# A state-space mixer with a 64-expert gate on one core: the time steps and decays of the next batch move from VectorE to POOL

## The chip, the core and the metric

The kernel runs on one core of one Trainium2 chip. The metric is the device time of one execution in microseconds (us), median of 3 runs: 571.22 before the change (571.12 to 571.49). The engines are named as in the profile: PE (TensorE, matmuls), PEld (its weight loads), DVE (VectorE), ACT (ScalarE), POOL (GpSimd) and SP (SyncE, which issues most DMAs).

## What is computed

For 8 batches of 512 tokens with 128 features, the reference normalises x, runs a chunked state-space layer (s) and a mixture of 64 experts with a shared expert (f), and returns x + s * silu(f). The change touches the time steps dt and what is made of them:

```python
dt = jnp.clip(jax.nn.softplus(dt_raw + dt_bias), 0.0001, 0.5)
...
log_dA = A * dt_                       # A = -exp(A_log), one per head
cum = jnp.cumsum(log_dA, axis=2)
ldm = cum[:, :, :, None, :] - cum[:, :, None, :, :]
decay = jnp.exp(jnp.where(causal, ldm, -jnp.inf))
x_dt = x_ * dt_[..., None]
```

The experts that lie beside it are chosen by top 8 of 64 and weighted by normalised sigmoids (the routing):

```python
_, idx = jax.lax.top_k(biased, TOP_K)
w = jax.nn.sigmoid(sel)
w = w / (jnp.sum(w, axis=-1, keepdims=True) + 1e-08)
h = jax.nn.silu(jnp.einsum('td,edf->etf', xf, W_up))
y = jnp.einsum('etf,efd->etd', h, W_down)
```

## The kernel before

One batch is worked on as a whole: T = 512 tokens in J = 4 chunks of 128 (P), H = 4 heads. The experts are taken in NP = 32 pairs, and with the shared expert there are NQ = 33 steps of the expert loop. In step p, PE makes the up product of pair p + 3 (`up`, three passes of 512 columns, lines 1077 to 1079) into one of four PSUM banks, ACT takes its silu in place (`activate`, L729), VectorE multiplies it by the routing weights `cwb` into a ring of seven tiles `prod` (`weigh`, L1015), and PE makes the down product of it some steps later (`down`, L1246), by a table `DOWN_SLOT`. `up(p)` waits until `prod` of pair p - 4 is made, since that empties its bank.

All other work is written into this loop by hand. Two generators run beside it for each batch: `scan(b)`, the state-space layer of the batch whose experts are running, and `enter(b + 1)`, the first half of the next batch: norm, projections, time steps, routing. Each `yield` gives the step of the expert loop after which the work behind it stands on its engine; the numbers are in the tables `SLOT` and `WHEN`. Every engine executes its own list strictly in this order, so an instruction that waits holds all that stands behind it on its engine. `merge` interleaves generators by step number.

The time steps in `enter` on VectorE (`time_steps`, lines 836 to 863): from `dtu` = exp(...), which ACT made, three operations give `dts`; then `dtq`, a polynomial of six terms in `dtl` (softplus as a log series), the clamp into `dt_`, `da` = dt * A, and its split into high and low parts `da_hi`, `da_lo`, `da_pair`. All tiles are 128 x 16. Before, the whole chain stands at step 31 (`dt_rest`). Out of the parts POOL makes, for each chunk, three spread tiles of 128 x 256 (`spread_pair`, `spread_hi`, `spread_lo`, L521), at steps 32, 32, 33, 33. PE uses `da` for `cum` (L1128) at step 2 of the next batch and the spread tiles for `between` (L1140 to L1142) at steps 2 to 5; ACT makes `decay` (L699) of that.

The routing of the next batch stands on VectorE at steps 22 to 28 (lines 872 to 907); its last operation (L907) writes `sig`, which PE transposes at step 29 (L1107). ACT copies that to `cws`, SP stores it in DRAM and spreads it back as `cwb`.

The first batch has no loop before it: its `enter(0)` runs alone, in the order of the steps, then the loop starts. The last batch has no `enter`.

Of the kernel before, what the change touches and what calls it, by code (L numbers as in the profile page):

```python
# [5 lines left out]
F32 = mybir.dt.float32  # L6
F32R = mybir.dt.float32r
ALU = mybir.AluOpType
# [3 lines left out]
P = 128  # L12
# [4 lines left out]
DT_MIN, DT_MAX = 1e-4, 0.5  # L17
# [5 lines left out]
LN_ODD = (11, 9, 7, 5, 3, 1)  # L23
# [6 lines left out]
HALF_P = P // 2  # L30
# [36 lines left out]
def build(nc, x, x_t, w_proj, w_out_t, conv_w, rows, w_up, w_down, ws_up, ws_down, cw_rows, out):  # L67
    NB, T, D = x.shape
    J = T // P
    E = rows.shape[1] - 8  # L70
    H = 4
# [13 lines left out]
    with ctx:  # L85
# [6 lines left out]
        def signal(name, per):  # L92
            return Signal(sem(name), per)
# [10 lines left out]
        neg_a = sb("neg_a", [P, H])  # L104
# [70 lines left out]
        for j in range(J):  # L175
# [5 lines left out]
            if j + 2 < J:  # L181
# [11 lines left out]
        DOWN_SLOT = [2, 3, 4, 4, 6, 7, 7, 9, 11, 12, 12, 13, 15, 16, 16, 18, 19, 20, 20, 20, 24, 24, 24, 25, 26,  # L193
                     27, 30, 31, 31, 32, 33, 35, 35]

        WHEN = {"c_parts": [7], "cum": [4], "taps": [2, 3, 3, 4, 4, 5], "xc": [5, 7], "spread": [32, 32, 33, 33], "decay": [6], "stats": [12],
                "xn": [15], "xl": [16], "dt": [22], "dt_exp": [23], "dt_rest": [31], "route": [22, 23],
                "sigmoid": [23, 24, 25, 26, 27, 27, 28]}

        def slot_of(fill):  # L200
# [65 lines left out]
        tap_done = [signal(f"conv_{g}_tap_done", K - 1) for g in range(G)]  # L266
        tap0_done = signal("first_taps_done", G)
        xc_ready = signal("xc_ready", G)
        dt_step, dt_exp = signal("dt_step_done", 8 + len(LN_ODD)), signal("dt_exp_ready", 1)
# [93 lines left out]
        def first(b):  # L363
            return isinstance(b, int) and b == 0
# [111 lines left out]
        @block.gpsimd  # L476
        def _(pool):
            for s in (var_ready, rstd_ready, xw_ready, mix_ready, yg_ready, rs_ready, stated_ready,
                      c_pair_ready, s_parts_ready, spread_ready):
                s.start(pool)  # L480

            pool.memset(ident[:, :], 0.0).then_inc(s_const, 1)
# [21 lines left out]
            def enter(b):  # L504
                yield WHEN["stats"][0]

                stats_ready.wait(pool, b)
                apart(pool)
                pool.tensor_scalar(var_e[:, :], mv[:, :, 1], LN_EPS, None, ALU.add).then_inc(var_ready.sem, 1)
                var_ready.wait(pool, b)  # L510
                pool.tensor_tensor(rstd[:, :], var_e[:, :], minus_half[:, :], ALU.pow).then_inc(rstd_ready.sem, 1)
                for j in range(J):
# [281 lines left out]
        def _(dve):  # L794
            for s in (stats_ready, xn_ready, xl_ready, cum_kept, *tap_done, dt_step, biased_ready,
                      top8_ready, replaced_ready, route_step, smask_ready, xdt_ready, yint_ready, y_ready,
                      state_ready, s_kept, da_step, prod_ready,
                      fin_step, fin_read):
                s.start(dve)
            def enter(b):  # L800
# [30 lines left out]
                def time_steps():  # L831
                    yield WHEN["dt_rest"][0]

                    dt_exp.wait(dve, b)

                    dve.tensor_scalar(dtr[:, :, :], dtu[:, :, :], 2.0, 0.5, ALU.add, ALU.mult).then_inc(dt_step.sem, 1)
                    dt_step.wait(dve, b, 2)
                    dve.reciprocal(dtr[:, :, :], dtr[:, :, :]).then_inc(dt_step.sem, 1)
                    dt_step.wait(dve, b, 3)
                    dve.tensor_tensor(dts[:, :, :], dtr[:, :, :], dtu[:, :, :], ALU.mult).then_inc(dt_step.sem, 1)  # L840
                    dt_step.wait(dve, b, 4)
                    dve.scalar_tensor_tensor(dtq[:, :, :], dts[:, :, :], 0.25, dts[:, :, :], ALU.mult, ALU.mult)\
                        .then_inc(dt_step.sem, 1)
                    dt_step.wait(dve, b, 5)
                    dve.tensor_scalar(dtl[:, :, :], dtq[:, :, :], 1.0 / LN_ODD[0], None, ALU.mult).then_inc(dt_step.sem, 1)
                    for n, odd in enumerate(LN_ODD[1:]):
                        dt_step.wait(dve, b, 6 + n)
                        dve.scalar_tensor_tensor(dtl[:, :, :], dtl[:, :, :], 1.0 / odd, (dtq if odd > 1 else dts)[:, :, :],
                                                 ALU.add, ALU.mult).then_inc(dt_step.sem, 1)
                    dt_step.wait(dve, b, 6 + len(LN_ODD) - 1)  # L850
                    xdt_ready.wait_previous(dve, b)
                    dve.tensor_scalar(dt_[:, :, :], dtl[:, :, :], DT_MIN, DT_MAX, ALU.max, ALU.min).then_inc(dt_step.sem, 1)
                    dt_step.wait(dve, b, 6 + len(LN_ODD))
                    filled["cum"].wait_previous(dve, b)
                    spread_ready.wait_previous(dve, b)
                    dve.tensor_tensor(da[:, :, :], dt_[:, :, :], neg_a[:, :].unsqueeze(1).to_broadcast([P, J, H]), ALU.mult)\
                        .then_inc(da_step.sem, 1)
                    da_step.wait(dve, b, 0)
                    dve.tensor_copy(da_hi[:, :, :], da[:, :, :]).then_inc(da_step.sem, 1)
                    da_step.wait(dve, b, 1)  # L860
                    dve.tensor_tensor(da_lo[:, :, :], da[:, :, :], da_hi[:, :, :].bitcast(F32), ALU.subtract).then_inc(da_step.sem, 1)
                    dve.tensor_copy(da_pair[0:HALF_P, :, :], da[0:HALF_P, :, :]).then_inc(da_step.sem, 1)
                    dve.tensor_tensor(da_pair[HALF_P:P, :, :], da[0:HALF_P, :, :], da_hi[0:HALF_P, :, :].bitcast(F32),  # L863
                                      ALU.subtract).then_inc(da_step.sem, 1)
                    dve.sem_inc(dt_step.sem, 1)

                def route():
                    yield WHEN["route"][0]

# [46 lines left out]
            def scan(b):  # L916
# [16 lines left out]
                def chunk_inputs(j):  # L933
# [2 lines left out]
                    filled["xct"].wait(dve, b, j)  # L936
                    (filled["y"].wait(dve, b, j - 2) if j >= 2 else filled["y"].wait_previous(dve, b, J - 2 + j))
                    (xw_ready.wait(dve, b, j - 2) if j >= 2 else xw_ready.wait_previous(dve, b, J - 2 + j))
                    dve.tensor_tensor(xdt[:, q, :].rearrange("p (h n) -> p h n", h=H),  # L939
                                      bank_of("xct", j)[:, 0:DI].rearrange("p (h n) -> p h n", h=H),  # L940
                                      dt_[:, j, :].unsqueeze(2).to_broadcast([P, H, HP]), ALU.mult).then_inc(xdt_ready.sem, 1)
# [394 lines left out]
```

## Time and profile before

| | |
|---|---|
| median of 3 runs | 571.22 us (571.12 to 571.49) |
| the profiled execution | 571.41 us |
| its span in the profile | 569.6 us |
| PE busy | 557.2 us, 98% of the span |
| VectorE busy | 381.5 us, 67% |
| POOL busy | 315.2 us, 55% |
| one batch in the steady part | 68.16 to 68.17 us |

The profile is one execution; times in its rows count from the start of the span. 1.8 us of the profiled time lie outside the span. A row of the timeline gives the start, the duration, the engine, the line, the operation, the tiles (written <- read) and, in brackets, how long the engine sat idle before it and what ended that. Two operations in a row on one engine can overlap by some hundredths in the rows. The chain of waits goes back from the last instruction: at each step to what released it, or to the instruction before it on its engine; in it the matmuls stand one behind the other, so that a piece longer than its like holds a wait.

### The profile page before, as it was taken

The page shows a single profiled execution, that of the slowest core. Times are in us where ns is not written, and L with a number is a line of the kernel's source. Part 1 is how long each engine was busy: PE and PEld are TensorE (multiplying, and loading weights), DVE is VectorE, ACT ScalarE, POOL GpSimd, SP SyncE. Part 2 cuts the span into 40 slices and gives each one's busy share as a digit, 9 for nine tenths or more (in the row PEclk, how much of TensorE's full clock was granted, in tenths as well). Part 3 has the DMA queues.
Part 4 walks back from the last instruction along what each step waited for, and adds up shares of the span by engine and source line. Part 5 has one row for each costly group of instructions (what it writes and reads, how often), then busy time and mean ns, then how long its engine had stood idle before and what let it go on. Part 6 is the DMA issues. An engine that isn't in the chain of part 4 may idle for free.

```text
span 569.6 us, 8410 instructions
## 1 busy us (share of the span) xinstructions
PE 557.2 (98%) x2402; PEld 384.7 (68%) x2402; DVE 381.5 (67%) x953; ACT 304.7 (53%) x623; POOL 315.2 (55%) x434
## 2 busy tenths in 40 slices
PE   6989999999999999999999999999999999999996
PEld 5857766677566776667756777666766677566763
DVE  3897486865866658766577747677486765865543
ACT  4882465834476363753649237483465734475332
POOL 4268816386183852649434692537817386182950
PEclk9999999999999999999999999999999999999999
DMA  7463325442156323544244432543225532156320
GB/s 254 173 213 142 127 75 193 150 166 108 51 187 214 135 74 106 182 168 165 75 138 148 168 129 75 177 158 139 110 77 191 187 138 83 51 200 203 135 88 18
DMA packets 28893, 79.36 MB, mean 139 GB/s; under 512 B 3120, under 2 KB 9648, under 8 KB 28592
## 3 DMA queue, kind: packets, MB, share of 16 engines
q1 hardware_dynamic: 28128, 78.53, 39.8%
q8 instruction: 20, 0.33, 0.2%
q10 hardware_dynamic: 720, 0.30, 0.2%
q14 instruction: 25, 0.20, 0.1%
HBM read 75.67 MB, written 3.15 MB: 138 GB/s over the span
## 4 chain that ended last, share of the span: by engine, by line
PE 95%; ACT 2%; DVE 2%; issue 1%; POOL 1%; POOLq 0%; DVEq 0%; ACTq 0%
PE bank L1246 38%; PE bank L1077 13%; PE bank L1079 12%; PE bank L1078 12%; PE bank L1187 5%; PE bank L1171 2%; PE bank L1198 2%; PE bank L1155 1%; PE bank L1163 1%; PE bank L1150 1%; PE bank L1140 1%; PE bank L1277 1%; PE bank L1192 1%; PE bank L1142 1%; PE bank L1141 1%
## 5 line engine op out<-in xcount | busy, mean ns | idle before, releaser
L1246 PE MATMUL bank<-prod,dn 128*128 128x512 f32 x512 | 246.8, 592 | 0.0
L1015 DVE TENSOR_TENSOR prod<-bank,cwb 128x512 f32<-128x512 f32 x256 | 172.4, 683 | 86.8 <-ACT bank L729 79.1
L729 ACT ACTIVATE bank<-bank 128x512 f32<-128x512 f32 x264 | 146.8, 580 | 50.1 <-PE bank L1079 48.8
L1077 PE MATMUL bank<-xl,up_hi 128*128 128x512 f32 x264 | 148.2, 561 | 2.2 <-DVE prod L1015 1.8
L1246 PEld LDWEIGHTS bank<-prod,dn 128*128 128x128 f32 x512 | 95.7, 189 | 56.0 <-issue 41.2
L1079 PE MATMUL bank<-xh,up_hi 128*128 128x512 f32 x264 | 104.2, 395 | 0.0
L1078 PE MATMUL bank<-xh,up_lo 128*128 128x512 f32 x264 | 103.6, 393 | 0.0
L532 POOL TENSOR_TENSOR mix<-decay,smask 128x512 f32<-128x512 f32 x32 | 42.2, 1318 | 69.3 <-DVE smask L945 69.1
L521 POOL TENSOR_TENSOR spread_pair<-upper_pair,da_pair 128x256 fp32r<-128x256 f32 x32 | 20.0, 626 | 95.4 <-DVE da_pair L863 95.4
L1077 PEld LDWEIGHTS bank<-xl,up_hi 128*128 128x128 f32 x264 | 50.0, 189 | 28.1 <-issue 16.3
L1078 PEld LDWEIGHTS bank<-xh,up_lo 128*128 128x128 f32 x264 | 50.2, 190 | 21.8 <-issue 20.1
L1079 PEld LDWEIGHTS bank<-xh,up_hi 128*128 128x128 f32 x264 | 49.6, 188 | 11.3
L922 DVE SCALAR_TENSOR_TENSOR xc<-xraw,conv_sb,xc 128x512 f32<-128x512 f32 x48 | 46.2, 963 | 9.2 <-ACT xc L673 8.6
L717 ACT ACTIVATE yint<-y 128x256 f32<-128x256 f32 x32 | 13.2, 412 | 72.7 <-DVE y L975 39.7
L575 POOL TENSOR_TENSOR yg<-y,sz 128x256 f32<-128x256 f32 x32 | 23.4, 731 | 43.0 <-DVE y L975 29.3
L554 POOL TENSOR_SCALAR s_pair<-state 64x256 fp32r<-64x256 f32 x48 | 40.6, 846 | 4.0
L1187 PEld LDWEIGHTS bank<-xdt,mix 128*128 128x128 f32 x256 | 32.4, 192 | 7.6 <-issue 7.6
L1187 PE MATMUL bank<-xdt,mix 128*128 128x64 f32 x256 | 32.1, 268 | 0.0
L586 POOL TENSOR_SCALAR yg<-yg,rs 128x256 f32<-128x256 f32 x32 | 29.8, 930 | 3.3
L708 ACT ACTIVATE ygt<-bank 128x256 f32<-128x256 f32 x32 | 12.0, 376 | 30.5 <-PE bank L1163 30.5
L1171 PEld LDWEIGHTS bank<-ygt,w_out_sb 128*128 128x128 f32 x128 | 19.3, 191 | 12.2 <-issue 11.5
L939 DVE TENSOR_TENSOR xdt<-bank,dt_ 128x256 f32<-128x256 f32 x32 | 13.6, 424 | 18.2 <-PE bank L1150 18.2
(154 smaller groups left out, 839.2 us busy)
## 6 DMA issues: line engine op xcount, KB each, us to landing
cwb<-cw_rows SPq DMA_DIRECT2D x127, 512.0 KB, 4.2
x_tok<-x SPq DMA_DIRECT2D x8, 256.0 KB, 2.9
dn<-w_down SPq DMA_DIRECT2D x2, 1024.0 KB, 12.3
x_res<-x_t SPq DMA_DIRECT2D x8, 256.0 KB, 2.6
out<-S SPq DMA_DIRECT2D x8, 256.0 KB, 4.3
landing<-w_up SPq DMA_DIRECT2D x3, 512.0 KB, 10.0
cw_rows<-cws SPq DMA_DIRECT2D x16, 64.0 KB, 2.1
prod<-w_up SPq DMA_DIRECT2D x1, 512.0 KB, 7.8
```

The costliest lines, as they stand in the source:

```text
L532: pool.tensor_tensor(mix[:, q, :, :], decay[:, j, :, :], smask[:, q, :].unsqueeze(1).to_broadcast([P, H, P]), ALU.mult).then_inc(mix_ready ...
L554: pool.tensor_scalar(s_pair[half_ * N:(half_ + 1) * N, j, :], state[0:N, j, :], 1.0, None, ALU.mult)\
L586: pool.tensor_scalar(yg[:, q, :], yg[:, q, :], rs[:, j:j + 1], None, ALU.mult).then_inc(yg_ready.sem, 1)
L729: act.activation(hid[:, :], hid[:, :], ACT.Silu).then_inc(u_read.sem, 1)
L922: dve.scalar_tensor_tensor(xc[:, g, :], xraw[:, g, k:k + T], conv_sb[:, g, k:k + 1], xc[:, g, :], ALU.mult, ALU.add).then_inc(tap_done[g]. ...
L1015: dve.tensor_tensor(prod[:, p % DEPTH, :], u_bank(b, p)[:, :], cwb[:, i % BLOCKS, k % 2, :], ALU.mult)\
L1077: pe.matmul(out_, lhs_hi, rhs_lo, start=start, stop=False)
L1078: pe.matmul(out_, lhs_lo, rhs_hi, start=False, stop=False)
L1079: return pe.matmul(out_, lhs_hi, rhs_hi, start=False, stop=stop)
L1171: last = pe.matmul(bank_of("outp", j)[:, 0:P], w_out_sb[:, g, :], ygt[:, q, g * P:(g + 1) * P], start=(g == 0), stop=(g == G - 1))
L1187: last = pe.matmul(ps[:, h * HP:(h + 1) * HP], mix[:, q, h, :], xdt[:, q, h * HP:(h + 1) * HP], start=True, stop=True)
L1246: pe.matmul(bank[Y_BANK][:, :], dn[:, k, :], prod[:, p % DEPTH, :], start=False, stop=(p == NP))\
```

## The change

VectorE keeps the first three operations of the time steps, up to `dts`, and does them at step 24 instead of 31. The other 13 instructions leave VectorE. POOL does their work in 17 instructions at step 25 (POOL has no fused operation here, so each term of the polynomial is a multiply and an add), each waiting for the one before except one; and the four groups of spread tiles follow at steps 26, 27, 28 and 29. A new semaphore `dt_made` counts POOL's steps; VectorE waits for it before it overwrites `dts` and before `xdt` (L939), which reads `dt_`. PE's and ACT's lists are the same as before.

```diff
-"spread": [32, 32, 33, 33] ... "dt_rest": [31],
+"spread": [26, 27, 28, 29] ... "dt_rest": [24], "dt_made": [25],
...
+        dt_made = signal("time_steps_made", 2 * len(LN_ODD))
...
+                yield WHEN["dt_made"][0]
+
+                dt_step.wait(pool, b)
+                pool.tensor_tensor(dtq[:, :, :], dts[:, :, :], dts[:, :, :], ALU.mult).then_inc(dt_made.sem, 1)
+                dt_made.wait(pool, b, 0)
+                pool.tensor_scalar(dtl[:, :, :], dtq[:, :, :], 0.25 ** (LN_ODD[0] // 2) / LN_ODD[0],
+                                   0.25 ** (LN_ODD[1] // 2) / LN_ODD[1], ALU.mult, ALU.add).then_inc(dt_made.sem, 1)
+                for n, odd in enumerate(LN_ODD[2:]):
+                    dt_made.wait(pool, b, 1 + 2 * n)
+                    pool.tensor_tensor(dtl[:, :, :], dtl[:, :, :], dtq[:, :, :], ALU.mult).then_inc(dt_made.sem, 1)
+                    dt_made.wait(pool, b, 2 + 2 * n)
+                    pool.tensor_scalar(dtl[:, :, :], dtl[:, :, :], 0.25 ** (odd // 2) / odd, None, ALU.add).then_inc(dt_made.sem, 1)
+                dt_made.wait(pool, b, 2 * len(LN_ODD) - 3)
+                pool.tensor_tensor(dtl[:, :, :], dtl[:, :, :], dts[:, :, :], ALU.mult).then_inc(dt_made.sem, 1)
...
+                pool.tensor_scalar(dt_[:, :, :], dtl[:, :, :], DT_MIN, DT_MAX, ALU.max, ALU.min).then_inc(dt_made.sem, 1)
+                dt_made.wait(pool, b)
+                filled["cum"].wait_previous(pool, b)
...
+                pool.tensor_tensor(da[:, :, :], dt_[:, :, :], neg_a[:, :].unsqueeze(1).to_broadcast([P, J, H]), ALU.mult)\
+                    .then_inc(da_step.sem, 1)
+                da_step.wait(pool, b, 0)
+                pool.tensor_scalar(da_hi[:, :, :], da[:, :, :], 1.0, None, ALU.mult).then_inc(da_step.sem, 1)
+                pool.tensor_scalar(da_pair[0:HALF_P, :, :], da[0:HALF_P, :, :], 1.0, None, ALU.mult).then_inc(da_step.sem, 1)
...
                     dve.tensor_tensor(dts[:, :, :], dtr[:, :, :], dtu[:, :, :], ALU.mult).then_inc(dt_step.sem, 1)
-                    dt_step.wait(dve, b, 4)
-                    dve.scalar_tensor_tensor(dtq[:, :, :], dts[:, :, :], 0.25, dts[:, :, :], ALU.mult, ALU.mult)\
-                        .then_inc(dt_step.sem, 1)
...
-                    for n, odd in enumerate(LN_ODD[1:]):
-                        dt_step.wait(dve, b, 6 + n)
-                        dve.scalar_tensor_tensor(dtl[:, :, :], dtl[:, :, :], 1.0 / odd, (dtq if odd > 1 else dts)[:, :, :],
-                                                 ALU.add, ALU.mult).then_inc(dt_step.sem, 1)
...
                     (xw_ready.wait(dve, b, j - 2) if j >= 2 else xw_ready.wait_previous(dve, b, J - 2 + j))
+                    dt_made.wait(dve, b)
                     dve.tensor_tensor(xdt[:, q, :].rearrange("p (h n) -> p h n", h=H),
```

The lines of the changed kernel are numbered anew: the routing's reciprocal L895 is L903 there, `prod` L1015 is L1024, the routing's last operation L907 is L915, the spread tiles L521 are L554.

VectorE at steps 24 to 32 of a batch before, from the routing's last operation to the first `prod` behind the time steps:

```order
L907 TENSOR_TENSOR sig<-sig,wrec 128x256
L1015 TENSOR_TENSOR prod<-bank,cwb 128x512 x3
L952 COPY S<-bank 128x128
L836 TENSOR_SCALAR dtr<-dtu 128x16
L838 RECIPROCAL dtr<-dtr 128x16
L840 TENSOR_TENSOR dts<-dtr,dtu 128x16
L842 SCALAR_TENSOR_TENSOR dtq<-dts 128x16
L845 TENSOR_SCALAR dtl<-dtq 128x16
L848 SCALAR_TENSOR_TENSOR dtl<-dtl,dtq 128x16 x4
...
L862 CAST da_pair<-da 64x16
L863 TENSOR_TENSOR da_pair<-da,da_hi 64x16
L1015 TENSOR_TENSOR prod<-bank,cwb 128x512
```

The same stretch of VectorE now, from the routing's first reciprocal on:

```order
L903 RECIPROCAL sig<-sig 128x64
L869 TENSOR_SCALAR dtr<-dtu 128x16
L871 RECIPROCAL dtr<-dtr 128x16
L874 TENSOR_TENSOR dts<-dtr,dtu 128x16
L1024 TENSOR_TENSOR prod<-bank,cwb 128x512
L961 COPY S<-bank 128x128
...
L915 TENSOR_TENSOR sig<-sig,wrec 128x256
L1024 TENSOR_TENSOR prod<-bank,cwb 128x512 x3
L961 COPY S<-bank 128x128
L1024 TENSOR_TENSOR prod<-bank,cwb 128x512
```

Three small operations have moved ahead of a `prod` and into the routing; the 13 others are gone from in front of the last `prod` of the batch.

POOL at the same steps before, behind the gating of the last chunk (`yg`):

```order
L584 TENSOR_TENSOR rs<-sse,minus_half 128x1
L586 TENSOR_SCALAR yg<-yg,rs 128x256
L521 TENSOR_TENSOR spread_pair<-upper_pair,da_pair 128x256
L521 TENSOR_TENSOR spread_hi<-upper,da_hi 128x256
L521 TENSOR_TENSOR spread_lo<-upper,da_lo 128x256
```

And now:

```order
L617 TENSOR_TENSOR rs<-sse,minus_half 128x1
L619 TENSOR_SCALAR yg<-yg,rs 128x256
L517 TENSOR_TENSOR dtq<-dts 128x16
L519 TENSOR_SCALAR dtl<-dtq 128x16
L523 TENSOR_TENSOR dtl<-dtl,dtq 128x16
L525 TENSOR_SCALAR dtl<-dtl 128x16
...
L541 TENSOR_TENSOR da_pair<-da,da_hi 64x16
L544 TENSOR_TENSOR da_lo<-da,da_hi 128x16
L554 TENSOR_TENSOR spread_pair<-upper_pair,da_pair 128x256
L554 TENSOR_TENSOR spread_hi<-upper,da_hi 128x256
```

The 17 small operations stand between the gating and the first spread tile; nothing else has changed its place on POOL.

For the first batch, VectorE's list before the loop is now:

```order
L898 TENSOR_TENSOR replaced<-replaced,biased 128x256
L903 RECIPROCAL sig<-sig 128x64
L869 TENSOR_SCALAR dtr<-dtu 128x16
L871 RECIPROCAL dtr<-dtr 128x16
L874 TENSOR_TENSOR dts<-dtr,dtu 128x16
L903 RECIPROCAL sig<-sig 128x64 x3
...
L915 TENSOR_TENSOR sig<-sig,wrec 128x256
L1013 TENSOR_TENSOR shared<-bank,shared 64x512
```

There too the three operations have come in behind the first reciprocal of the routing; before, all 16 stood between the routing's last operation and `shared`.

## Rows read from the trace of the kernel before

**Rows 1.** The page: busy time and chain by engine; a group (busy, mean ns, idle before).
```profile
PE 557.2 (98%) x2402; PEld 384.7 (68%) x2402; DVE 381.5 (67%) x953; ACT 304.7 (53%) x623; POOL 315.2 (55%) x434
...
PE 95%; ACT 2%; DVE 2%; issue 1%; POOL 1%; POOLq 0%; DVEq 0%; ACTq 0%
...
L1015 DVE TENSOR_TENSOR prod<-bank,cwb 128x512 f32<-128x512 f32 x256 | 172.4, 683 | 86.8 <-ACT bank L729 79.1
```

**Rows 2.** Busy time in seven stretches of one batch each, from 60 to 537.16, summed.
```profile
sum 477.16, PE 477.09 PEld 327.33 DVE 323.96 ACT 260.16 POOL 268.23; mean PE 68.16 PEld 46.76 DVE 46.28 ACT 37.17 POOL 38.32
```

**Rows 3.** Chain of waits near 151 us (start, us, piece), and PEld's timeline there.
```profile
151.49 0.36 PE bank L1077
151.85 0.23 PE bank L1078
...
152.16 0.20 PEld L1107 LDWEIGHTS bank<-ident,sig 128*128 128x128 f32 x2 [0.29 <-issue]
```

**Rows 4.** PEld's timeline at the fourth between product of a batch.
```profile
172.00 0.19 PEld L1140 LDWEIGHTS bank<-spread_pair,later_pair 128*128 128x128 f32 x1 [0.44 <-ACT decay L699]
```

**Rows 5.** Timeline of VectorE, steps 24 to 32 of the second batch.
```profile
144.53 0.54 DVE L895 RECIPROCAL sig<-sig 128x64 f32<-128x64 f32 x1
...
148.64 0.69 DVE L1015 TENSOR_TENSOR prod<-bank,cwb 128x512 f32<-128x512 f32 x1 [0.92 <-ACT bank L729]
...
149.82 0.42 DVE L898 TENSOR_TENSOR sig<-sig,replaced 128x256 f32<-128x256 f32 x1
...
150.62 0.68 DVE L1015 TENSOR_TENSOR prod<-bank,cwb 128x512 f32<-128x512 f32 x1
...
151.62 0.43 DVE L907 TENSOR_TENSOR sig<-sig,wrec 128x256 f32<-128x256 f32 x1
...
154.35 0.17 DVE L836 TENSOR_SCALAR dtr<-dtu 128x16 f32<-128x16 f32 x1
...
155.04 0.17 DVE L842 SCALAR_TENSOR_TENSOR dtq<-dts 128x16 f32<-128x16 f32 x1
...
157.42 0.17 DVE L863 TENSOR_TENSOR da_pair<-da,da_hi 64x16 fp32r<-64x16 f32 x1
```

**Rows 6.** Timeline of POOL over the same steps.
```profile
144.45 0.19 POOL L581 TENSOR_SCALAR sse<-ss 128x1 f32<-128x1 f32 x1 [0.93 <-ACT yint L717]
144.72 0.57 POOL L584 TENSOR_TENSOR rs<-sse,minus_half 128x1 f32<-128x1 f32 x1
145.40 0.93 POOL L586 TENSOR_SCALAR yg<-yg,rs 128x256 f32<-128x256 f32 x1
157.67 0.61 POOL L521 TENSOR_TENSOR spread_pair<-upper_pair,da_pair 128x256 fp32r<-128x256 f32 x1 [11.35 <-DVE da_pair L863]
```

**Rows 7.** VectorE beside POOL: timelines near 121 us; then two lines' durations (ns, min/median/max).
```profile
120.48 0.72 POOL L557 TENSOR_TENSOR s_low<-state,s_pair 64x256 fp32r<-64x256 f32 x1
...
120.64 1.42 DVE L815 TENSOR_SCALAR x_tok<-x_tok,mv,rstd 128x128 f32<-128x128 f32 x4
...
L815 DVE TENSOR_SCALAR x_tok<-x_tok,mv,rstd x32: 332/336/661, 8.7 to 462.5; 128x128 f32<-128x128 f32 x32
...
L1022 DVE TENSOR_TENSOR S<-S,gate_t x8: 691/940/959, 93.7 to 565.8; 128x512 f32<-128x512 f32 x8
```

**Rows 8.** The start: timelines of VectorE, POOL and PE, and one piece of the chain.
```profile
17.73 1.78 DVE L895 RECIPROCAL sig<-sig 128x64 f32<-128x64 f32 x4
...
20.87 0.42 DVE L907 TENSOR_TENSOR sig<-sig,wrec 128x256 f32<-128x256 f32 x1
...
24.53 0.61 POOL L521 TENSOR_TENSOR spread_pair<-upper_pair,da_pair 128x256 fp32r<-128x256 f32 x1 [15.98 <-DVE da_pair L863]
...
25.00 0.60 ACT cwb L784
...
25.81 0.68 DVE L1015 TENSOR_TENSOR prod<-bank,cwb 128x512 f32<-128x512 f32 x1
...
31.65 0.50 PE L1077 MATMUL bank<-xl,up_hi 128*128 128x512 f32 x1 [1.52 <-DVE prod L1015]
```

More of the change, by code:

```diff
@@ L194, in build @@
                      27, 30, 31, 31, 32, 33, 35, 35]
-        WHEN = {"c_parts": [7], "cum": [4], "taps": [2, 3, 3, 4, 4, 5], "xc": [5, 7], "spread": [32, 32, 33, 33], "decay": [6], "stats": [12],
-                "xn": [15], "xl": [16], "dt": [22], "dt_exp": [23], "dt_rest": [31], "route": [22, 23],
+        WHEN = {"c_parts": [7], "cum": [4], "taps": [2, 3, 3, 4, 4, 5], "xc": [5, 7], "spread": [26, 27, 28, 29], "decay": [6], "stats": [12],
+                "xn": [15], "xl": [16], "dt": [22], "dt_exp": [23], "dt_rest": [24], "dt_made": [25], "route": [22, 23],
                 "sigmoid": [23, 24, 25, 26, 27, 27, 28]}
@@ L268, in build @@
         xc_ready = signal("xc_ready", G)
-        dt_step, dt_exp = signal("dt_step_done", 8 + len(LN_ODD)), signal("dt_exp_ready", 1)
+        dt_made = signal("time_steps_made", 2 * len(LN_ODD))
+        dt_step, dt_exp = signal("dt_step_done", 5), signal("dt_exp_ready", 1)
         spread_ready = signal("spread_ready", 3 * J)
@@ L478, in _ @@
             for s in (var_ready, rstd_ready, xw_ready, mix_ready, yg_ready, rs_ready, stated_ready,
-                      c_pair_ready, s_parts_ready, spread_ready):
+                      c_pair_ready, s_parts_ready, spread_ready,
+                      dt_made, da_step):
                 s.start(pool)
@@ new lines, in enter @@
+                dt_made.wait(pool, b, 2 * len(LN_ODD) - 2)
+                xdt_ready.wait_previous(pool, b)
+                pool.tensor_scalar(dt_[:, :, :], dtl[:, :, :], DT_MIN, DT_MAX, ALU.max, ALU.min).then_inc(dt_made.sem, 1)
+                dt_made.wait(pool, b)
+                filled["cum"].wait_previous(pool, b)
+                if first(b):
+                    pool.wait_ge(s_setup, 3)
+                pool.tensor_tensor(da[:, :, :], dt_[:, :, :], neg_a[:, :].unsqueeze(1).to_broadcast([P, J, H]), ALU.mult)\
+                    .then_inc(da_step.sem, 1)
@@ new lines, in enter @@
+                da_step.wait(pool, b, 0)
+                pool.tensor_scalar(da_hi[:, :, :], da[:, :, :], 1.0, None, ALU.mult).then_inc(da_step.sem, 1)
+                pool.tensor_scalar(da_pair[0:HALF_P, :, :], da[0:HALF_P, :, :], 1.0, None, ALU.mult).then_inc(da_step.sem, 1)
+                da_step.wait(pool, b, 2)
+                pool.tensor_tensor(da_pair[HALF_P:P, :, :], da[0:HALF_P, :, :], da_hi[0:HALF_P, :, :].bitcast(F32),
+                                   ALU.subtract).then_inc(da_step.sem, 1)
@@ L512, in enter @@
+                da_step.wait(pool, b, 3)
+                pool.tensor_tensor(da_lo[:, :, :], da[:, :, :], da_hi[:, :, :].bitcast(F32), ALU.subtract).then_inc(da_step.sem, 1)
                 for j in range(J):
@@ L796, in _ @@
                       top8_ready, replaced_ready, route_step, smask_ready, xdt_ready, yint_ready, y_ready,
-                      state_ready, s_kept, da_step, prod_ready,
+                      state_ready, s_kept, prod_ready,
                       fin_step, fin_read):
@@ L839, in time_steps @@
                     dt_step.wait(dve, b, 3)
+                    dt_made.wait_previous(dve, b)
                     dve.tensor_tensor(dts[:, :, :], dtr[:, :, :], dtu[:, :, :], ALU.mult).then_inc(dt_step.sem, 1)
-                    dt_step.wait(dve, b, 4)
-                    dve.scalar_tensor_tensor(dtq[:, :, :], dts[:, :, :], 0.25, dts[:, :, :], ALU.mult, ALU.mult)\
-                        .then_inc(dt_step.sem, 1)
-                    dt_step.wait(dve, b, 5)
-                    dve.tensor_scalar(dtl[:, :, :], dtq[:, :, :], 1.0 / LN_ODD[0], None, ALU.mult).then_inc(dt_step.sem, 1)
-                    for n, odd in enumerate(LN_ODD[1:]):
-                        dt_step.wait(dve, b, 6 + n)
-                        dve.scalar_tensor_tensor(dtl[:, :, :], dtl[:, :, :], 1.0 / odd, (dtq if odd > 1 else dts)[:, :, :],
-                                                 ALU.add, ALU.mult).then_inc(dt_step.sem, 1)
[L850 to L865, printed above, removed]
                 def route():
```

## The prediction

> **What bounds the kernel now.** I read the page first, then the seven stretches of one batch each, then the chain of waits inside one batch, then the timelines of VectorE and POOL around it. PE is busy for 98% of the span and holds 95% of the chain that ends last; VectorE, with 67% busy, holds 2% [rows 1]. In the seven steady stretches PE is busy for 477.09 of 477.16 us, 68.16 a batch, while VectorE has 46.28 and POOL 38.32 [rows 2]. So in the steady part, work taken off VectorE is worth nothing by its duration. It can only matter at a place where PE waits. I find two in a batch that are worth naming. At 151.49 a pass of 512 columns takes 0.36 in the chain where its like takes 0.23 [rows 3]: PE waits 0.13 for the `prod` that VectorE began at 150.62 [rows 5]. At 172.00 PE's weight load for the fourth `between` product has stood idle for 0.44, waiting for ACT's `decay` [rows 4]; weights are loaded while PE multiplies, so I put 0.3 of it on PE. Right behind the first of these, PE transposes the routing weights: their weight load begins at 152.16 [rows 3], 0.11 after VectorE's L907 has ended (151.62 + 0.43 = 152.05) [rows 5]. That is the sensitive point: PE takes `sig` as soon as it is there, so each delay of L907 is a delay of PE, in each of the seven batches that prepare a next one.
>
> The other place where VectorE counts is the start, before the loop is full: at 31.65 PE has stood for 1.52 us for a `prod` [rows 8].
>
> **The change, part by part.**
>
> *Thirteen instructions leave VectorE at step 31.* They ran from 155.04 to 157.42 + 0.17 = 157.59 [rows 5], 2.55 us a batch, eight times 20.4 us in all. PE had no wait behind them, so I cost their going at 0 in the steady part. What is late next is what was late before: PE itself.
>
> *Three instructions move from step 31 to step 24.* They take 155.04 - 154.35 = 0.69 us [rows 5] and now stand behind the reciprocal of 144.53. All that VectorE does after it comes up to 0.69 later, until its next idle time. That is the 0.92 us in which it waits for ACT before the `prod` of 148.64 [rows 5], so from there on everything is in time again with 0.23 to spare. In between two `prod` tiles are late; PE needs them four pairs later, and the chain has no lengthened piece there. I take 0; if that cover of 0.92 were gone, it would cost at most 0.69 a batch.
>
> *Seventeen instructions on POOL.* POOL's gating ends at 145.40 + 0.93 = 146.33; then POOL sat idle for 11.35 us until the spread tiles at 157.67 [rows 6], so the chain fits in idle time. No row shows an operation of 128 x 16 on POOL. The nearest rows are 0.19 for 128 x 1 (`sse`) and 0.61 for 128 x 256 (`spread_pair`); a dependent operation begins 144.72 - (144.45 + 0.19) = 0.08 after the end of the one before [rows 6]. A step is thus between 0.27 and 0.69; 16 elements are nearer to 1 than to 256, and I take 0.25 + 0.08 = 0.33. Seventeen steps then take 5.6 us (4.6 to 11.7), and the first spread tile begins at about 152.0 (150.9 to 158.1). The users are PE's four `between` products in the next batch, the fourth of them at 172.00 [rows 4]; twelve tiles from the late end on, at 0.6 each, are done by 165.3, so even that hides there.
>
> *The spread tiles come some 5.7 us earlier*, 12 of 0.57 to 0.61 us, to about 159. VectorE's work there is almost all `prod`, which does not react to POOL: its mean over 256 is 0.683 [rows 1], and with POOL idle, in the row of 150.62, it takes 0.68 [rows 5]. What does react is a VectorE operation that reads two tiles of SBUF or runs a scalar operation on one. The four L815 of a batch begin 0.16 behind POOL's `s_low`; the longest of this line takes 0.66, the median 0.336, so one waits up to 0.32. L1022 has a median of 0.940 beside the spread tiles, and its last, at 565.8, where POOL has none, takes 0.691: it waits 0.25 [rows 7]. The operations of this kind at risk are L898 (149.82) and L907 (151.62) [rows 5]. By my estimate of 152.0 the first spread tile comes 0.4 behind L907's start, and VectorE is first. Cost 0, but with little margin; the case in which it isn't is the main rival.
>
> *The small POOL operations beside L898, L903 and L907.* Does an operation of 16 elements hold VectorE up too? `s_low` ends at 121.20, in the middle of the four L815; behind it POOL runs operations of one element, as in [rows 6]. The four take 1.42, that is 0.66 and three more at 0.25, less than the median of one, since two in a row overlap [rows 7]. So operations of one element cost VectorE nothing that can be seen. For 16 elements I take 0.02 a batch, bounds 0 and 0.36 (three waits of half a small operation, 0.12 each): 7 x 0.02 = 0.1 us.
>
> A rule of the Trainium skill speaks against this change here: SBUF — State Buffer, section "Who interferes with whom", says that VectorE and GpSimd share one pair of ports and that "whoever issues first gets the shared pair for the whole instruction". By that rule each small operation would hold L898 or L907 for the rest of its duration, and the sum would be the 573.9 of the third rival below; by that rule the trace agrees beside the 0.72 us `s_low`, and it doesn't beside the operations of one element [rows 7].
>
> *The start.* The three operations come in behind the first of four reciprocals (17.73), so L907 ends at 21.29 + 0.69 = 21.98 at the latest. Everything up to the second copy of `cwb` on ACT, which ends at 25.60, can be late by 0 to 0.69; PE and ACT have work of their own between, so I take 0.2. Against this, VectorE began the `prod` that needs this copy only at 25.81 [rows 8], 0.2 after the copy, because the time steps stood before it; that wait goes. The two cancel. POOL's chain begins at 17.73 + 0.46 + 0.69 = 18.9, takes 5.6 and ends at 24.5; the spread tiles began at 24.53 before [rows 8]. So they begin when they did. If a step took 0.40, they would be 1.2 late; half of that is hidden by the 1.52 in which PE waits anyway [rows 8]. Sum for the start: 0 and a tenth for what I overlook, +0.1, bounds -0.3 and +0.7.
>
> **Sum.** 571.41 for the profiled execution, + 0.1 for the routing, + 0.1 for the start: 571.6. The median of the three runs lies 0.19 below that execution, so I forecast 571.4 for the median.
>
> **Rivals.** A difference under 0.2%, 1.14 us, is about what a measurement of this kernel cannot tell from no change.
>
> *The spread meets the routing (slower).* If POOL's chain takes under 5.3 us, a step of 0.31 instead of 0.33, the first spread tile begins before 151.62, and L907 waits for it. For it: the margin is only 0.4. Against it: the chain can itself be held once by L898's 0.42, and 0.25 for 16 elements is not much above the 0.19 for one. Price: 0.25 a batch (L1022's), seven times: 1.75, so 573.1; at worst L815's 0.31 and a bit, 573.8.
>
> *VectorE's slack reaches PE (faster).* With 2.55 us less in each batch VectorE could run ahead so that the waits at 151.49 and 172.00 vanish. Price: (0.13 + 0.3) x 7 = 3.0, so 568.4. Against it: the `prod` of 150.62 comes behind one that waited 0.92 for ACT, so VectorE has no backlog there that could shrink, and the wait at 172.00 is one for ACT. Both waits come from the loop PE to ACT to PE, which keeps its length.
>
> *Each small operation holds VectorE (slower).* Three waits of 0.12 in a batch, seven times: 2.5, so 573.9. Against it: the L815 rows.
>
> That POOL's chain is far slower than thought, so that `da` comes no earlier than before, would change nothing in the steady part: up to a step of 0.6 the spread tiles still begin before 157.67.
>
> **How the numbers follow.** Forecast 0.69 (all of it within 0.2%); the spread meets the routing 0.19 (0.13 slower, 0.06 within); small operations hold VectorE 0.06 (0.05 slower, 0.01 within); slack reaches PE 0.06 (0.06 faster). Together: faster 0.06, same 0.76, slower 0.18. The range leaves out the gain's case below and the worse half of the two slower cases above, some 0.18 in all: below, the start's bound on the median's scale, 571.22 - 0.3, and a tenth, 570.8; above, 573.2, just over the main rival's price.
>
> **What would show it.** Right: the seven stretches still 68.16 us of PE; VectorE's busy time lower by some 18 to 20 us and POOL's higher by 17 x 8 x 0.25 = 34 us; L907's successor (L915) at 0.42 to 0.43 in all batches; the first spread tile some 5.7 us after POOL's gating ends. The main rival: L915 at 0.6 or more, and the weight load for the transposes later against the pass before it, by as much. The third: L906 and L915 each longer by a tenth or so with the spread tiles clearly behind them. The gain: the 0.36 piece at 0.23, and the weight load at the fourth `between` product without its wait. Wrong altogether: a stretch of other length without any of these, or a start that differs by over 1 us.

## The result, and the profile after

The changed kernel takes 573.74 us (median) against 571.18 for the kernel before in the same comparison: 1.0049 times as long, 95% interval 1.0036 to 1.0062. That is 2.5 us slower. The forecast was 571.4, with a range of 570.8 to 573.2; the result lies outside, on the side of the main rival.

The page of the changed kernel, first as in [rows 1]: busy time by engine and the chain that ended last by engine and line. Then the seven stretches of 68.17 us from 60 us on, as in [rows 2] (columns: stretch, length, busy time of each engine).

```profile
PE 558.1 (98%) x2402; PEld 384.4 (67%) x2402; DVE 361.5 (63%) x849; ACT 304.7 (53%) x623; POOL 341.9 (60%) x570
...
PE 92%; DVE 3%; ACT 2%; issue 1%; POOL 1%; POOLq 0%; DVEq 0%; ACTq 0%
PE bank L1255 37%; PE bank L1086 12%; PE bank L1088 12%; PE bank L1087 12%; PE bank L1196 5%; PE bank L1180 2%; PE bank L1207 2%; PE bank L1164 1%; PE bank L1172 1%; PE bank L1159 1%; PE bank L1149 1%; DVE prod L1024 1%; DVE sig L915 1%; PE
```

```profile
128.17:196.33 68.16, 67.84 (x292) 46.38 (x291) 44.22 (x105) 36.81 (x76) 41.38 (x69) 1.00 0.38 136
196.33:264.50 68.17, 68.17 (x294) 46.65 (x293) 43.91 (x105) 37.16 (x76) 41.59 (x70) 1.00 0.40 138
...
469.00:537.16 68.16, 68.16 (x291) 46.47 (x289) 41.32 (x94) 36.87 (x76) 40.29 (x68) 1.00 0.38 134
sum 477.16, PE 475.57 PEld 325.27 DVE 305.56 ACT 258.92 POOL 288.59; mean PE 67.94 PEld 46.47 DVE 43.65 ACT 36.99 POOL 41.23
```

The work moved as it should: VectorE is busy 20.0 us less, POOL 26.7 us more. But PE, which was idle for 0.07 us in these seven stretches, is now idle for 1.59, and `sig` L915 has appeared in the chain. L915 is the routing's last operation, L907 in the kernel before. PE idles in five stretches (0.32 in the first one shown) and not in the third and the seventh.

The place is found by setting the start of each PE instruction beside that of the same instruction before. Until 34 us the two kernels drift apart by only 0.05 us. From then on PE falls behind at a single place in a batch, the transposes of `sig` (L1116, before L1107): by 0.44, 0.44, 0.08, 0.44, 0.44, 0.44 and 0.08 us. That is 2.4 us. Another 0.16 lies ahead of PE's first instruction, which starts 5.40 us into the span instead of 5.24; together they make the 2.5. (The rows show less of it as idle time, 0.31 of 0.44 below, since the row of the pass before, L1088, is recorded as 0.40 long, while in the kernel before the transposes begin 0.27 behind the start of that pass.)

One of the five batches: timelines of VectorE, POOL and PE around 152 us, to be read against [rows 3], [rows 5] and [rows 6].

```profile
149.26 0.69 DVE L1024 TENSOR_TENSOR prod<-bank,cwb 128x512 f32<-128x512 f32 x1 [0.75 <-ACT bank L762]
...
150.44 0.45 DVE L906 TENSOR_TENSOR sig<-sig,replaced 128x256 f32<-128x256 f32 x1
...
152.27 0.85 DVE L915 TENSOR_TENSOR sig<-sig,wrec 128x256 f32<-128x256 f32 x1
```

```profile
146.02 0.93 POOL L619 TENSOR_SCALAR yg<-yg,rs 128x256 f32<-128x256 f32 x1
146.92 0.21 POOL L517 TENSOR_TENSOR dtq<-dts 128x16 f32<-128x16 f32 x1
147.22 0.20 POOL L519 TENSOR_SCALAR dtl<-dtq 128x16 f32<-128x16 f32 x1
147.51 0.22 POOL L523 TENSOR_TENSOR dtl<-dtl,dtq 128x16 f32<-128x16 f32 x1
147.82 0.27 POOL L525 TENSOR_SCALAR dtl<-dtl 128x16 f32<-128x16 f32 x1
...
151.92 0.22 POOL L544 TENSOR_TENSOR da_lo<-da,da_hi 128x16 fp32r<-128x16 f32 x1
152.22 0.61 POOL L554 TENSOR_TENSOR spread_pair<-upper_pair,da_pair 128x256 fp32r<-128x256 f32 x1
152.79 0.80 POOL L554 TENSOR_TENSOR spread_hi<-upper,da_hi 128x256 fp32r<-128x256 f32 x1
```

```profile
152.56 0.40 PE L1088 MATMUL bank<-xh,up_hi 128*128 128x512 f32 x1
153.26 0.41 PE L1116 MATMUL bank<-ident,sig 128*128 128x128 f32 x2 [0.31 <-DVE sig L915]
```

And the third batch, where next to nothing is lost: VectorE, POOL, PE.

```profile
220.86 0.49 DVE L915 TENSOR_TENSOR sig<-sig,wrec 128x256 f32<-128x256 f32 x1
...
220.85 0.22 POOL L544 TENSOR_TENSOR da_lo<-da,da_hi 128x16 fp32r<-128x16 f32 x1
221.15 0.67 POOL L554 TENSOR_TENSOR spread_pair<-upper_pair,da_pair 128x256 fp32r<-128x256 f32 x1
...
221.16 0.39 PE L1088 MATMUL bank<-xh,up_hi 128*128 128x512 f32 x1
221.49 0.41 PE L1116 MATMUL bank<-ident,sig 128*128 128x128 f32 x2
```

In the second batch POOL's first spread tile begins at 152.22, 0.05 ahead of L915. L915 then takes 0.85 instead of 0.43, and PE's transposes follow the pass before them by 153.26 - 152.56 = 0.70. In the third batch the spread tile comes 0.29 behind the start of L915; L915 takes 0.49, and the transposes follow by 0.33. So far this is a coincidence in time, seen seven times. Whether the spread tile is the cause, or only a neighbour of it, the experiments have to say.

### The profile page after: what moved, and what is told of

It is laid out like the page before. It is cut to its first block, busy times and chain, and to the rows that moved or that the text cites. A ratio compares the mean times of both kernels' runs of the same rounds, so it can differ in the third digit from the quotient of the medians.

```text
span 572.2 us, 8475 instructions
## 1 busy us (share of the span) xinstructions
PE 558.1 (98%) x2402; PEld 384.4 (67%) x2402; DVE 361.5 (63%) x849; ACT 304.7 (53%) x623; POOL 341.9 (60%) x570
## 4 chain that ended last, share of the span: by engine, by line
PE 92%; DVE 3%; ACT 2%; issue 1%; POOL 1%; POOLq 0%; DVEq 0%; ACTq 0%
PE bank L1255 37%; PE bank L1086 12%; PE bank L1088 12%; PE bank L1087 12%; PE bank L1196 5%; PE bank L1180 2%; PE bank L1207 2%; PE bank L1164 1%; PE bank L1172 1%; PE bank L1159 1%; PE bank L1149 1%; DVE prod L1024 1%; DVE sig L915 1%; PE bank L1201 1%; PE bank L1151 1%
## 5 line engine op out<-in xcount | busy, mean ns | idle before, releaser
L1024 DVE TENSOR_TENSOR prod<-bank,cwb 128x512 f32<-128x512 f32 x256 | 172.4, 683 | 88.7 <-ACT bank L762 79.2
L1088 PE MATMUL bank<-xh,up_hi 128*128 128x512 f32 x264 | 104.2, 395 | 0.0
L1088 PEld LDWEIGHTS bank<-xh,up_hi 128*128 128x128 f32 x264 | 49.6, 188 | 11.4
L930 DVE SCALAR_TENSOR_TENSOR xc<-xraw,conv_sb,xc 128x512 f32<-128x512 f32 x48 | 45.0, 938 | 10.9 <-ACT xc L706 10.3
L596 POOL TENSOR_SCALAR c_pair<-ct 64x512 fp32r<-64x512 f32 x8 | 12.1, 1508 | 25.3 <-ACT ct L713 25.3
L630 POOL TENSOR_TENSOR S<-S,x_res 128x512 f32<-128x512 f32 x7 | 9.1, 1295 | 29.9 <-DVE S L1031 29.9
```

The costliest lines, as they stand in the source:

```text
L930: dve.scalar_tensor_tensor(xc[:, g, :], xraw[:, g, k:k + T], conv_sb[:, g, k:k + 1], xc[:, g, :], ALU.mult, ALU.add).then_inc(tap_done[g]. ...
L1024: dve.tensor_tensor(prod[:, p % DEPTH, :], u_bank(b, p)[:, :], cwb[:, i % BLOCKS, k % 2, :], ALU.mult)\
L1088: return pe.matmul(out_, lhs_hi, rhs_hi, start=False, stop=stop)
```

## The experiments

**Theory.** POOL's first spread tile, when it begins ahead of L915, holds L915 up by some 0.42 us, and PE pays for it since it takes `sig` at once. **Rival A.** The three operations inserted at step 24 make VectorE late. **Rival B.** POOL's seventeen small operations hold VectorE's routing.

**1. The spread tile behind the routing.** The changed kernel, with one wait more on POOL:

```
                for j in range(J):
                    yield WHEN["spread"][j]
+                   if j == 0:
+                       route_step.wait(pool, b)
```

> The changed kernel, but POOL's first spread tile of a batch also waits for the last operation of the routing on VectorE (L915, sig times 1/sum); it then begins some 0.4 to 0.5 us later. Nothing else is moved. Theory (the spread meets the routing: the first spread tile begins 0.045 us before L915 and holds it up by 0.43 us in five of seven batches): L915 takes 0.42 to 0.43 in all batches, PE's weight load for the transposes of sig is back at its old distance, and the time is 571.2 to 571.4 us, as the kernel before. Rival A (the three operations inserted at step 24 make VectorE late): L915's wait is only a sign of it, the time stays at 573 or more. Rival B (POOL's seventeen small operations hold VectorE): stays at 573 or more, too. If half of the loss is left, 572.5, both have a share.

Measured: 571.49 us, 1.0003 of the kernel before (0.9994 to 1.0011), which took 571.24 beside runs 1 to 4 and 571.22 beside runs 5 and 6. Timelines of VectorE and POOL, second batch, and the sum of the seven stretches:

```profile
151.48 0.43 DVE L917 TENSOR_TENSOR sig<-sig,wrec 128x256 f32<-128x256 f32 x1
...
152.04 0.61 POOL L556 TENSOR_TENSOR spread_pair<-upper_pair,da_pair 128x256 fp32r<-128x256 f32 x1 [0.68 <-POOL da_lo L544]
...
sum 477.16, PE 477.10 PEld 326.91 DVE 303.95 ACT 260.11 POOL 289.58; mean PE 68.16 PEld 46.70 DVE 43.42 ACT 37.16 POOL 41.37
```

The row of the spread tile names `da_lo`, which had long ended; what came last was the added wait, for L917, whose end is 151.48 + 0.43 = 151.91. The routing's last operation (now L917) takes 0.42 to 0.43 in all batches, PE's idle time in the steady part is back at 0.06, and the loss is gone, although the three operations and the seventeen small ones stand where the change put them. Rivals A and B fall. The sum also says what the change is worth without the meeting: VectorE has 20 us less in the seven stretches, and the time is that of the kernel before.

**2. One small operation more.** The changed kernel with `da_lo` made twice on POOL, which puts the spread tile off by one step and adds to what rival B blames:

```
+               pool.tensor_tensor(da_lo[:, :, :], da[:, :, :], da_hi[:, :, :].bitcast(F32), ALU.subtract).then_inc(da_step.sem, 1)
+               da_step.wait(pool, b, 4)
```

> The changed kernel, but POOL makes da_lo twice, one behind the other, so that the first spread tile begins one step of POOL's chain (0.20 + 0.085 = 0.29 us) later and meets nothing it waits for on purpose; the results are the same numbers. Theory: the first spread tile begins about 0.25 us behind the start of L915 in the five batches where it began 0.045 before it, as it did in the two batches without loss; L915 takes 0.43 to 0.49 there (a small POOL operation just ahead of it costs up to 0.06), the time is 571.3 to 571.8. Rival B (small operations cost VectorE): one more of them makes it slower, over 573.9. Rival A (the inserted operations): 573.7 as it is.

Measured: 571.75 us, 1.0009 (0.9999 to 1.0020). POOL and VectorE in the third batch:

```profile
219.87 0.22 POOL L546 TENSOR_TENSOR da_lo<-da,da_hi 128x16 fp32r<-128x16 f32 x1
220.17 0.67 POOL L556 TENSOR_TENSOR spread_pair<-upper_pair,da_pair 128x256 fp32r<-128x256 f32 x1
...
219.91 0.46 DVE L917 TENSOR_TENSOR sig<-sig,wrec 128x256 f32<-128x256 f32 x1
```

More work on POOL made the kernel 2 us faster. The small operation beginning 0.04 ahead of the routing's last operation costs that operation 0.03 (0.46 against 0.43); the spread tile, which now begins 0.26 behind it, costs it nothing that can be seen. Here it is POOL whose operation is held: its tile takes 0.67 instead of 0.61.

**3. The spread tile one step earlier.** The changed kernel with `da_lo` made behind the second spread tile instead of ahead of the first:

```
-               pool.tensor_tensor(da_lo[:, :, :], da[:, :, :], da_hi[:, :, :].bitcast(F32), ALU.subtract).then_inc(da_step.sem, 1)
                ...
+                       if j == 0 and part is da_lo:
+                           pool.tensor_tensor(da_lo[:, :, :], da[:, :, :], da_hi[:, :, :].bitcast(F32), ALU.subtract)\
+                               .then_inc(da_step.sem, 1)
+                           da_step.wait(pool, b)
```

> The changed kernel, but da_lo is made behind the second spread tile and not ahead of the first, so that the first spread tile begins one step (0.29 us) earlier, some 0.33 us before L915 would start. If VectorE's operation has to wait until a given time before the spread tile's end, then L915 waits 0.43 - 0.29 = 0.14 us in five batches and 0.43 in the two batches where the tile came 0.29 late so far, unless the next spread tile holds it again: 571.2 + 5 x 0.14 + 2 x 0.4 = 572.7 (572 to 573). If the wait does not depend on when the tile began (a slowdown of VectorE while POOL is busy, not a lock), L915 stays at 0.85 in all batches: 574.2. If it takes more than one spread tile to be let in: over 575. Rivals A and B: 573.7 as it is.

Measured: 572.66 us, 1.0030 (1.0018 to 1.0041), near the reckoning with a fixed point of release (572.7). That the totals agree so closely is in part luck: expected were waits of 0.14 in five batches and about 0.4 in two, and the trace shows 0.18 in all seven. VectorE and POOL in the third batch, the line's eight durations (ns, min/median/max), and one stretch of the start (columns as above; the last three are the granted clock, the DMA share and GB/s):

```profile
222.05 0.61 DVE L919 TENSOR_TENSOR sig<-sig,wrec 128x256 f32<-128x256 f32 x1
...
221.76 0.61 POOL L558 TENSOR_TENSOR spread_pair<-upper_pair,da_pair 128x256 fp32r<-128x256 f32 x1
222.33 0.79 POOL L558 TENSOR_TENSOR spread_hi<-upper,da_hi 128x256 fp32r<-128x256 f32 x1
...
L919 DVE TENSOR_TENSOR sig<-sig,wrec x8: 424/606/607, 21.3 to 495.5; 128x256 f32<-128x256 f32 x8
...
32.00:34.00 2.00, 2.00 (x5) 1.25 (x6) 1.97 (x4) 1.60 (x4) 2.00 (x3) 0.55 1.03 391
```

The tile begins 0.29 ahead, and the routing's operation is held for 0.61 - 0.43 = 0.18 in all seven batches (the first batch has the 424). Begun 0.05 ahead, it held it for 0.42. Both times VectorE's operation ends as if it had been started 0.47 us after the tile's start, 0.29 + 0.18 and 0.05 + 0.42, which is 0.14 before the tile's recorded end. So it is held up to a given time of POOL's operation, and not slowed in proportion. What that time goes by shows in the smaller `da_lo` ahead of the same VectorE operation: `da_lo`, recorded with 0.22, begins 0.04 ahead in run 2 and costs 0.03, and begins 0.01 ahead in the third batch of the changed kernel and costs 0.06. Either way the hold ends 0.07 after its start and 0.15 before its recorded end. The constant is thus the distance to the end of POOL's operation, 0.14 to 0.15, and not the 0.47 from its start. The runs do not tell whether POOL lets VectorE in that much before its recorded end, or whether VectorE's operation can do its first 0.14 without what POOL holds. The next tile, recorded from 0.28 behind the start of VectorE's operation on, was itself held (0.79).

In this kernel PE falls behind by 0.19 to 0.20 a batch at the transposes, seven times 1.4 us. The profiled execution took 574.61 us, while the five others took 572.62 to 572.86: it lost some 2.0 us once, at the start, where PE had stood idle for 1.85 us and its granted clock was then 0.55 from 32 to 34 us (last row) and 0.60 in the next 2 us, near the lower of its two levels (1.2 GHz). The seven batches come after that, and there PE's distance from the kernel before grows at the transposes and hardly elsewhere.

**4. The three operations alone.** The kernel before, with the first three operations at step 24 and the other thirteen on VectorE at step 31:

```
-                "dt_rest": [31]
+                "dt_rest": [24, 31]
                 ...
+                    yield WHEN["dt_rest"][1]
                     dt_step.wait(dve, b, 4)
```

> The kernel before, with the three operations (1 + u, its reciprocal, the quotient) at step 24 on VectorE as in the change, and the remaining thirteen on VectorE at step 31, POOL as before. Theory (0.69 us of insertion is absorbed by the 0.92 us in which VectorE waits for ACT): 571.2, within 0.3; VectorE's wait before the product tile falls from 0.92 to about 0.2 to 0.75. Rival A (the insertion delays the routing): 0.3 us or more in each of seven batches, 573 or more.

Measured: 571.13 us, 1.0000 (0.9991 to 1.0010). The product tile behind the insertion, on VectorE's timeline:

```profile
148.38 0.69 DVE L1016 TENSOR_TENSOR prod<-bank,cwb 128x512 f32<-128x512 f32 x1 [0.75 <-ACT bank L729]
```

VectorE still waits 0.75 for ACT there, as in the changed kernel. The insertion costs nothing, and rival A is out on its own too. Most of the cover lies earlier: in the kernel before, VectorE had waited for PE ahead of the copy of `S` behind the first reciprocal, and in this run that wait is gone:

```profile
145.96 0.29 DVE L952 COPY S<-bank 128x128 f32<-128x128 f32 x1 [0.22 <-PE bank L1171]
```

**5. Another POOL operation that begins first.** If a long POOL operation holds VectorE, then the kernel before may pay for one as well. POOL's two `c_pair` operations (64 x 512) stand beside VectorE's convolution operations (`xc`, L922), and [rows 4] shows PE waiting for ACT's `decay` right there; ACT in turn waits for `xc` in its own list. The kernel before with one wait more:

```
                 filled["y"].wait_previous(pool, b)
+                tap_done[G - 1].wait(pool, b)
                 pool.tensor_scalar(c_pair[0:N, :], ct[0:N, :], 1.0, None, ALU.mult).then_inc(c_pair_ready.sem, 1)
```

> The kernel before, and only one edit: POOL's first c_pair operation (64 x 512) also waits for the last of VectorE's convolution operations of the batch, which it runs beside now (these take 0.98 to 1.60 us there against 0.74 alone, and ACT and PE's fourth between product wait 0.2 to 0.4 us a batch behind them). Theory (a long POOL operation that begins first holds VectorE, and PE pays where a consumer follows at once, as with the spread tile and L915): 0.2 to 0.3 us a batch are gained, 569 to 570 us. Rival (PE's wait at the fourth between product comes from ACT's own order and not from this hold): 571.2, as the kernel before. Slower, 572 or more, if c_pair itself is then late for PE.

Measured: 569.00 us, 0.9961 (0.9948 to 0.9973): 2.2 us faster than the kernel before. The kernel before in one batch, POOL, VectorE and ACT, and the convolution operations' durations (ns, min/median/max); then the durations in this one, its first `c_pair` operation, ACT's operation on `xc`, and its weight load for the fourth `between` product, which answers to [rows 4]:

```profile
167.59 1.52 POOL L563 TENSOR_SCALAR c_pair<-ct 64x512 fp32r<-64x512 f32 x1 [0.88 <-ACT ct L680]
169.19 1.26 POOL L565 TENSOR_TENSOR c_pair<-ct,c_pair 64x512 fp32r<-64x512 f32 x1
...
167.79 0.98 DVE L922 SCALAR_TENSOR_TENSOR xc<-xraw,conv_sb,xc 128x512 f32<-128x512 f32 x1
...
169.39 1.61 DVE L922 SCALAR_TENSOR_TENSOR xc<-xraw,conv_sb,xc 128x512 f32<-128x512 f32 x1
...
168.80 0.63 ACT L685 ACTIVATE xc<-xc 128x512 f32<-128x512 f32 x1 [0.21 <-DVE xc L922]
...
L922 DVE SCALAR_TENSOR_TENSOR xc<-xraw,conv_sb,xc x48: 740/912/1608, 26.4 to 513.1; 128x512 f32<-128x512 f32 x48
```

```profile
L923 DVE SCALAR_TENSOR_TENSOR xc<-xraw,conv_sb,xc x48: 737/752/990, 26.2 to 510.0; 128x512 f32<-128x512 f32 x48
...
171.62 1.48 POOL L564 TENSOR_SCALAR c_pair<-ct 64x512 fp32r<-64x512 f32 x1 [5.42 <-DVE xc L923]
...
168.06 0.63 ACT L686 ACTIVATE xc<-xc 128x512 f32<-128x512 f32 x1
...
171.26 0.19 PEld L1141 LDWEIGHTS bank<-spread_pair,later_pair 128*128 128x128 f32 x1 [0.22 <-ACT decay L700]
```

The convolution operations fall to 0.75 in the median, ACT's wait of 0.21 for `xc` is gone, the wait for `decay` falls from 0.44 to 0.22, and PE, set beside the kernel before instruction by instruction, gains about 0.3 a batch (0.27 to 0.33), all of it at this `between` product and the passes behind it. The order "POOL holds VectorE, VectorE holds ACT, ACT holds PE" was thus in the kernel before, though VectorE and ACT had only 2% each of the chain there [rows 1].

The length of POOL's operation is not what counts: the first `c_pair` operation, a scalar operation on one tile recorded with 1.52, costs the `xc` begun 0.20 behind it only 0.24 (0.98 against 0.74 alone), and it is this 0.24 that reaches ACT. The second, which reads two tiles and is recorded with 1.26, costs the `xc` begun 0.20 behind it 0.86, up to 0.19 before its end.

**6. Both waits.** The changed kernel with the wait of 1 and the wait of 5.

> The changed kernel with both waits on POOL: the first spread tile behind the routing (as in the run before, 571.49 us) and the first c_pair operation behind the last convolution operation. Theory: both holds are gone, the same gain as the kernel before has from the second wait alone, 569 to 570 us. Rival: 571.3 to 571.5, as with the first wait alone.

Measured: 569.27 us, 0.9966 (0.9954 to 0.9978). The gain of the second wait adds to the first's repair: 571.49 - 569.27 = 2.2. It is not better than run 5: with the chain on POOL or on VectorE, the kernel takes the same time within what these runs can tell.

## Why the prediction was wrong

**The step that failed** is the size of POOL's chain, and with it "the first spread tile comes 0.4 behind L907's start ... Cost 0". I put a step at 0.25 + 0.08 = 0.33 and the chain at 5.6 us; from L517 (146.92) to L554 (152.22) it took 5.30, a step of 0.312. The operations took 0.20 to 0.28, 0.235 on average, and one of the seventeen pairs, `da_hi` and `da_pair`, isn't dependent and follows without a gap. In the sum, the term that was put at 0 measured 2.4 us: runs 1 to 3 show it come and go with the tile's place. Counted from the start of POOL's gating, the spread tile came 6.20 us later instead of 6.6. The prediction named 5.3 us as the point from which the rival decides; the chain hit that point and the tile won by 0.05 us. A margin of 0.4 spread over seventeen steps that no row showed is 0.024 a step. (How many steps the chain has is the kernel's choice: its first multiply and add stand in one instruction, and whether POOL could join the others was not tried.) My own bounds for the tile, 150.9 to 158.1, had L907 inside; that was no ground to call the cost 0.

**The main rival** had the right mechanism and too small a price. I took 0.25 a batch from L1022, at worst 0.31 from L815. Run 3 shows what the price depends on: the time left until 0.14 before the tile's recorded end, 0.47 after its start. The trace of the kernel before had this already. L1022, with 0.69 alone, stands there behind a spread tile like this one:

```profile
161.67 0.61 POOL L521 TENSOR_TENSOR spread_hi<-upper,da_hi 128x256 fp32r<-128x256 f32 x1
...
161.90 0.94 DVE L1022 TENSOR_TENSOR S<-S,gate_t 128x512 f32<-128x512 f32 x1 [1.51 <-ACT gate_t L739]
```

It began 0.22 behind the tile and was held 0.25, so until 0.47 after the tile's start; begun with it, it would have paid 0.47 by the same reckoning. Of L815 the same can be said: it began 0.16 behind `s_low` and was held 0.32 [rows 7], until 0.48 after the start. I read both prices without the offsets at which they were paid. The worst case was 0.47 x 7 = 3.3 us, not the 2.2 behind the 573.8. In five of seven batches L915 came 0.05 behind the tile and paid 0.42; in the other two it paid 0.06 to `da_lo` and not to the tile. 5 x 0.42 and 2 x 0.06 make 2.2 of the 2.5 us. The upper end of the range, 573.2, stood on the price that was too small.

**Thirteen instructions off VectorE at 0:** right. With the meeting taken away (run 1) the time is the same with 20 us less on VectorE.

**Three instructions at step 24, covered by the 0.92:** right (run 4). The cover has 0.75 left instead of the 0.23 I reckoned with; only 0.17 of it was used. The three operations delay the next `prod` by 0.48 and not by 0.69 (from the start of the first reciprocal to the start of the `prod` it is 1.00 in the changed kernel, 1.01 in run 4, 0.52 before), and 0.30 of that is taken up ahead of the copy of `S`, where the wait of 0.22 for PE is gone and the copy now overlaps the `prod` by 0.08 (run 4).

**The small operations:** forecast 0.02 a batch, bounds 0 and 0.36. L906 takes 0.44 to 0.45 instead of 0.42, and a small operation just ahead of the routing's last operation costs that 0.03 (run 2) to 0.06 (third batch of the changed kernel). The size was right, and the third rival's price, 0.12 each, is out. Its mechanism is not: L915's losses fit the same reckoning as the tile's, since a `da_lo` of 0.22 that holds until 0.15 before its end can cost at most 0.07. The rule of the Trainium skill for it, SBUF — State Buffer, section "Who interferes with whom", says that whoever issues first has the shared ports "for the whole instruction". The trace agrees in kind for the spread tile and for `da_lo`: what L915 pays falls with its offset, one for one. In length it comes out 0.14 to 0.15 under the recorded duration of POOL's operation, and beside the first `c_pair` operation far under it (0.44 of 1.52, in the rows of the kernel before shown with run 5).

**The start:** forecast +0.1. Counted from PE's first instruction, PE is 0.05 behind by 34 us, and still waits 1.51 for the `prod` where it had waited 1.52 [rows 8]; the spread tile began at 24.75 (24.5 forecast). Right in the main, though the routing's last operation ended at 22.14, past the 21.98 that I had called the latest. The 0.16 ahead of PE's first instruction was not foreseen; PE keeps it in this kernel. It is there in runs 1 and 2 as well, but PE has made it up there by 20 us; what it comes from stays open.

**The gain's case** is out as I argued it: a shorter list on VectorE moved neither wait (0.37 and 0.45 in run 1). But the ground I gave for the wait at 172.00, that it comes from a loop from PE to ACT to PE, was wrong for half of it. Run 5 shortened it, since VectorE, held by POOL, had been late for ACT. That run 5 gave back just the 0.3 that I put on PE is in part luck, as 0.22 of the wait is still there.

**What stays open.** In the third and the seventh batch POOL's gating begins 0.28 us later against VectorE, which is why these two were spared; in the kernel before and in the six runs no batch shows that. It arises ahead of POOL's `sse`: ACT ends `yint` at the same distance from L915 in all seven batches (7.4 us), but POOL begins `sse` 0.48 behind that in these two and 0.20 in the others. Why it does is not known. The loss therefore depended on an offset of a few hundredths between two engines. With the tile 0.26 behind the start of the routing's operation it cost nothing (run 2); an offset between that and 0.05 ahead was not run.

## What to carry to other kernels

Work moved to an idle engine brings its successors forward too, and what counts is whether one of these begins just ahead of an operation that the bounding engine takes at once. Where a forecast says "0.4 us later", see how many unmeasured steps lie behind the 0.4, and charge the meeting its full price if the bounds include it. And a price read from a row holds only for the offset at which it was paid: add the offset before using it as a worst case. A wait on the idle engine that puts its operation behind the critical one cost nothing here; look for such pairs in the kernel as it stands, too: here one wait gave 2.2 us, and moving sixteen operations gave nothing even with the meeting taken away.

## What the runs showed of the hardware

- A VectorE operation that reads two SBUF tiles and begins behind a POOL operation that reads two ends as if it had been started 0.14 to 0.15 us before the recorded end of POOL's: L915 and its like behind a spread tile of 0.61, 0.05 and 0.29 behind its start (the changed kernel, run 3) and behind `da_lo` of 0.22 (run 2, third batch of the changed kernel), and L1022 behind `spread_hi` in the kernel before. For `xc` behind the second `c_pair` operation it is 0.19; for L815, a scalar operation on one tile, behind `s_low` 0.24.
- Behind a POOL scalar operation on one tile, the first `c_pair` operation of 1.52, `xc` begun 0.20 behind it lost only 0.24 (kernel before).
- It goes the other way as well: the tile behind L915 took 0.80 instead of 0.61, and one that began 0.26 behind the routing's operation 0.67 (run 2). Both ended 0.47 behind VectorE's operation.
- POOL operations of 128 x 16 take 0.20 to 0.28 us where VectorE has not begun just ahead of them, and a dependent one begins 0.08 to 0.09 after the end of the one before: 17 steps in 5.30 us.
- L906 and the routing's last operation lose 0.02 to 0.06 us beside small POOL operations.
